# Three sage layers in one block, own products two tiles ahead, moments first and gathers ahead of factors

### What is the reference?

```python
x, src, dst, edge_attr_64 = _rec_inputs()        # x: 10000 x 512 f32, dst sorted, 2500 edges
h = jnp.maximum(_layernorm(x, axis=-1), 0.0)
x = x + _L1_gnn_ref(h, src, dst, L1_gnn_W_self, L1_gnn_W_neigh, L1_gnn_b)
...
def _L1_gnn_ref(x, src, dst, W_self, W_neigh, b):
    n = x.shape[0]
    deg = jax.ops.segment_sum(jnp.ones_like(dst, dtype=x.dtype), dst, num_segments=n)
    deg = jnp.maximum(deg, 1.0)[:, None]
    h = x
    for l in range(3):
        h_neigh = jax.ops.segment_sum(h[src], dst, num_segments=n) / deg
        rst = h @ W_self[l] + h_neigh @ W_neigh[l] + b[l]
        rst = jax.nn.relu(rst)
        nrm = jnp.sqrt(jnp.sum(rst * rst, axis=-1, keepdims=True))
        h = rst / jnp.maximum(nrm, 1e-12)
    return h
```

### Which lines change?

The three layers share one block and one set of tiles. A layer waits, tile by tile, for the last use of each buffer in the layer before. The next layer's own weights are loaded once the last own product is done, its bias after the last product has been scaled, its neighbours' weights at the end of SyncE's program for the layer. In layers 0 and 1, TensorE does own products two tiles (AHEAD) before the neighbours' products and edge sums. The gathered rows have three buffers for two, the gather lags one step less and stands before the factors in GpSimd's step, and the moments of gathered rows are the first stage of VectorE's step in place of the last.

```diff
+AHEAD = 2
...
         def load(self, sp, t, kind):
             b = t.buf(self.n)
+            if self.like and isinstance(t.t, int) and t.t < self.n:
+                sp.wait_ge(self.like.s_added, ET)
...
         def clear(self, dve, *others):
             for ap in others:
                 nc.vector.memset(ap, 0.0)
+            if self.like:
+                dve.wait_ge(self.like.s_on, ET)
...
         def gather(self, pool, e):
             b = e.buf(self.nm)
+            if self.like and e.t < self.nm:
+                pool.wait_ge(self.like.s_lo, ET)
             wait_count(pool, self.s_lo, e.t + 1 - self.nm)
...
-            sums = EdgeSums(ctx, phase, h_d[l] if l else x1_d, MEAN, scale_in, 2, halves, ps_a, normed=l == 0)
+            self.sums = EdgeSums(ctx, phase, h_d[l] if l else x1_d, MEAN, self.scale_in, 3, halves, self.ps_a,
+                                 normed=l == 0, like=before.sums if before else None)
...
+            def next_weights(v):
+                if after and isinstance(v.t, int) and v.t == NT - 2:
+                    sp.wait_ge(self.s_own, 1)
+                    after.load_weights(sp)
...
+                if after and isinstance(v.t, int) and v.t == NT - 1:
+                    sp.wait_ge(self.s_r, NT)
+                    after.load_bias(sp)
...
-                    pipeline(sp, NT, (FT - 3, edge_load), (2, store), (3, turn), edges=(edge_load,), loop_end=LOOP_END)
-                    for b in range(4):
-                        sp.wait_ge(turn_out[b], 16 * ((NT + 3 - b) // 4))
-                for b in range(nh):
-                    sp.wait_ge(h_out[b], 16 * ((NT + nh - 1 - b) // nh))
+                pipeline(sp, NT, (0, next_weights), (FT - 3, edge_load), (2, store), (3, turn), edges=(edge_load,),
+                         loop_end=LOOP_END)
+                sp.wait_ge(self.s_mm, NT)
+                after.load_neighbour_weights(sp)
...
-                             (FT - 2, edge_factors), (FT - 3, edge_gather),
+                         (FT - 4, edge_gather), (FT - 2, edge_factors),
...
-                    pipeline(pool, NT, *node_stages, (FT - 3, edge_gather), edges=(edge_gather,), loop_end=LOOP_END)
+                pipeline(pool, NT, *node_stages, (FT - 4, edge_gather), edges=(edge_gather,), loop_end=LOOP_END)
...
-                    pipeline(dve, NT, (0, z_sum), (FT - 2, edge_add), (0, length), (0, clamp), (2, lo_rows),
-                             (FT - 2, edge_lo), (FT - 3, edge_moments), edges=edges, loop_end=LOOP_END)
+                pipeline(dve, NT, (FT - 3, edge_moments), (0, z_sum), (FT - 2, edge_add), (0, length), (0, clamp),
+                         (2, lo_rows), (FT - 2, edge_lo), edges=edges, loop_end=LOOP_END)
...
-                pe.wait_ge(s_w, 32)
+            pe.wait_ge(self.s_w, 16)
...
-                pipeline(pe, NT, (0, project), *turns, (FT - 2, edge_sums), edges=(edge_sums,), loop_end=LOOP_END)
+                pipeline(pe, NT, (0, own), (AHEAD, neighbours), (FT - 2 + AHEAD, edge_sums), edges=(edge_sums,),
+                         loop_end=LOOP_END)
...
-    for l in range(3):
-        sage_layer(l)
+    sage_layers()
```

More of the change, by code:

```diff
@@ L1221, in _, with last_use, __init__ @@
                     of_end(s, FINISH - 1, lambda q: carry(q, 1))
+    def last_use(n, b):
+        return NT - 1 - (NT - 1 - b) % n
     class Carry:
[L1230 to L1233, removed]
+        def __init__(self, ctx, phase, n=2, like=None):
+            self.n, self.like = n, like
+            self.w0 = like.w0 if like else [sb(ctx, f"{phase}_w0{b}", [P, P]) for b in range(n)]
+            self.on = like.on if like else [sb(ctx, f"{phase}_on{b}", [P, C]) for b in range(2)]
             self.s_zero, self.s_added, self.s_on = sems(phase, "zero added on")
@@ new lines, in gnn_program, with __init__, halves, takes_over @@
+    class SageLayer:
+        def __init__(self, ctx, l, shared, before):
+            self.l, self.before, self.final = l, before, l == 2
+            phase = f"s{l}"
+            self.scale_in = SCALE_LN if l == 0 else SCALE_UNIT
+            self.scale_out = SCALE_LN if self.final else SCALE_UNIT
+            self.unit = f"self{l}"
+            self.w, self.wn, self.bias = shared["w"], shared["wn"], shared["bias"]
+            self.ps_z, self.ps_t, self.ps_a, self.junk = (shared[n] for n in ("ps_z", "ps_t", "ps_a", "junk"))
+            self.en, self.em, self.rn, self.aT = (shared[n] for n in ("en", "em", "rn", "aT"))
+            self.f = sb(ctx, f"{phase}_f", [P, 1])
+            rows, others = shared["rows"], shared["others"]
+            if self.final:
+                self.g, self.x1, self.h3 = rows[0:2], others, rows[2:4]
+                self.turned = self.h3
+                self.x_in, self.x_out, self.norm = pair(phase, "xin", 4), pair(phase, "xout", 4), Norm(ctx, f"{phase}_norm")
+            else:
+                self.g = self.turned = rows
+                self.halves16 = [t[:, :].bitcast(F16) for t in others]
+                self.turn_out = pair(phase, "turnout", 4)
+            self.ng = self.nh = len(self.g)
+            (self.s_w, self.s_wn, self.s_bias, self.s_f, self.s_own, self.s_mm, self.s_r, self.s_en, self.s_em, self.s_rn,
+             self.s_h, self.s_turn, self.s_hi, self.s_lo, self.s_x2, self.s_h3, self.s_slot, self.s_slot_i) = sems(
+                phase, "w wn bias f own mm r en em rn h turn hi lo x2 h3 slot sloti")
+            self.s_turned = self.s_h3 if self.final else self.s_h
+            self.h_out = pair(phase, "hout", self.nh)
+            def halves(e):
+                t = self.aT[e.buf(2)]
+                return tuple(t[:, k * D:(k + 1) * D].rearrange("p (c n) -> p c n", c=C) for k in range(2))
+            self.sums = EdgeSums(ctx, phase, h_d[l] if l else x1_d, MEAN, self.scale_in, 3, halves, self.ps_a,
+                                 normed=l == 0, like=before.sums if before else None)
+            if l == 0:
+                self.dst_sf = sb(ctx, "s0_dst_sf", [P, ET])
+        def takes_over(self, v, n):
+            return self.before is not None and isinstance(v.t, int) and v.t < n
+        def rows_stored(self, eng, b):
+            eng.wait_ge(self.h_out[b], 16 * ((NT + self.nh - 1 - b) // self.nh))
+        def rows_turned(self, eng, b):
+            eng.wait_ge(self.turn_out[b], 16 * ((NT + 3 - b) // 4))
+        def load_weights(self, sp):
+            sp.dma_start(self.w[:, :], split_d[self.unit][:, :]).then_inc(self.s_w, 16)
+        def load_bias(self, sp):
+            sp.dma_start(self.bias[:, :], wide(bsage[self.l])).then_inc(self.s_bias, 16)
+        def load_neighbour_weights(self, sp):
+            sp.dma_start(self.wn[:, :], split_d[f"neigh{self.l}"][:, :]).then_inc(self.s_wn, 16)
+        def sync(self, sp, after):
+            def next_weights(v):
+                if after and isinstance(v.t, int) and v.t == NT - 2:
+                    sp.wait_ge(self.s_own, 1)
+                    after.load_weights(sp)
+            def edge_load(e):
+                self.sums.load(sp, e)
+            def load_x(v):
+                b = v.buf(4)
+                if self.takes_over(v, 4):
+                    self.before.rows_turned(sp, b)
+                wait_count(sp, self.x_out[b], 16 * v.uses(4))
+                sp.dma_start(self.x1[b][:, :], slot_rows(x1_d, v.t)).then_inc(self.x_in[b], 16)
+            def store_x2(v):
+                b = v.buf(4)
+                sp.wait_ge(self.s_x2, v.t + 1)
+                sp.dma_start(slot_rows(x2_d, v.t), self.x1[b][:, :]).then_inc(self.x_out[b], 16)
+            def store(v):
+                b = v.buf(self.nh)
+                if after and isinstance(v.t, int) and v.t == NT - 1:
+                    sp.wait_ge(self.s_r, NT)
+                    after.load_bias(sp)
+                sp.wait_ge(self.s_turned, v.t + 1)
+                sp.dma_start(slot_rows(h_d[self.l + 1], v.t), self.turned[b][:, :]).then_inc(self.h_out[b], 16)
+            def turn(v):
+                b = v.buf(4)
+                sp.wait_ge(self.s_lo, v.t + 1)
+                sp.dma_start_transpose(
+                    slots16[:, bass.ds(v.t * 2 * D, 2 * D)].rearrange("p (c n) -> p c n", n=P),
+                    self.halves16[b]).then_inc(self.turn_out[b], 16)
+            if self.final:
+                pipeline(sp, NT, (FT - 3, edge_load), (3, store_x2), (5, store), (1, load_x), edges=(edge_load,),
+                         loop_end=LOOP_END)
+                for b in range(self.nh):
+                    self.rows_stored(sp, b)
+                for b in range(4):
+                    sp.wait_ge(self.x_out[b], 16 * ((NT + 3 - b) // 4))
+            else:
+                pipeline(sp, NT, (0, next_weights), (FT - 3, edge_load), (2, store), (3, turn), edges=(edge_load,),
+                         loop_end=LOOP_END)
+                sp.wait_ge(self.s_mm, NT)
+                after.load_neighbour_weights(sp)
+        def gpsimd(self, pool):
+            def factor(v):
+                b = v.buf(2)
```

(239 more changed lines are left out.)

194 lines of the change are left out of this document (15 added, 179 removed).

### What did one profiled run look like?

The page is one execution under the profiler, slowest core; times in us unless marked ns, Lnnn a source line. Parts: engine busy times, 40 slices in busy tenths (PEclk is TensorE's granted clock), DMA queues, the critical chain, the costliest instruction groups (busy, mean ns, idle before and its releaser), DMA issues. The chain is left out here.

```text
span 2973.6 us, 45046 instructions
## 1 busy us (share of the span) xinstructions
PE 2450.1 (82%) x13328; PEld 1425.9 (48%) x13328; DVE 1950.1 (66%) x4623; ACT 1531.0 (51%) x2250; POOL 1195.6 (40%) x1984
## 2 busy tenths in 40 slices
PE   0146898889887999799997987979999998899964
PEld 0134555434343445344453545756666665344443
DVE  8754788668665886599875444648888888223333
ACT  8144676345333543255433774648888877222270
POOL 3645775426332332255554541104444444001145
PEclk9998999999998999899998998989999999899976
DMA  5063453368765888666654322223333344101177
GB/s 193 19 246 103 146 160 117 105 160 205 147 123 132 203 189 153 154 224 220 198 182 161 100 80 94 82 87 111 126 114 126 128 143 139 48 0 48 50 254 301
DMA packets 379310, 414.16 MB, mean 139 GB/s; under 512 B 198240, under 2 KB 237573, under 8 KB 376206
## 3 DMA queue, kind: packets, MB, share of 16 engines
q1 hardware_dynamic: 350510, 337.43, 38.1%
q0 software_dynamic: 28640, 74.78, 8.6%
HBM read 172.55 MB, written 198.32 MB: 125 GB/s over the span
## 5 line engine op out<-in xcount | busy, mean ns | idle before, releaser
L217 PE MATMUL s_ps_z<-s_w,slots 128*128 128x512 f16 x2844 | 642.9, 383 | 42.1 <-DMA s_bias<-in_L_gnn_b 42.1
L217 PEld LDWEIGHTS s_ps_z<-s_w,slots 128*128 128x128 f16 (+1 forms) x2844 | 280.2, 99 | 361.4 <-DMA s_bias<-in_L_gnn_b 43.3
L1571 ACT ACTIVATE s_g<-s_g,s_rn 128x512 f32<-128x512 f32 x237 | 170.0, 717 | 287.9 <-POOL s_rn L1461 287.9
L1461 POOL TENSOR_TENSOR s_rn<-s_em,minus_half 128x1 f32<-128x1 f32 x237 | 178.5, 753 | 253.1 <-DVE s_em L1515 244.6
L1500 DVE SCALAR_TENSOR_TENSOR s_g<-s_ps_z,s_f,s_bias 128x512 f32<-128x512 f32 x237 | 178.0, 751 | 138.0 <-PE s_ps_z L217 129.7
L2427 PE MATMUL z_ps_z<-slots,z_w 128*128 128x512 f16 (+1 forms) x960 | 212.3, 381 | 8.8 <-DMA z_w<-split_root 8.8
L2294 PE MATMUL u_ps_z<-slots,u_w 128*128 (+2 forms) x1920 | 215.6, 273 | 0.0
L2294 PEld LDWEIGHTS u_ps_z<-slots,u_w 128*128 128x128 f16 x1920 | 187.0, 98 | 22.2
L2396 DVE BATCH_NORM_STATS2 z_stats<-slots 128x6 f32<-128x512 f32 (+1 forms) x76 | 52.2, 687 | 186.7 <-ACT slots L2413 186.7
L1508 DVE SCALAR_TENSOR_TENSOR s_junk<-s_g 128x512 f32<-128x512 f32 x237 | 164.6, 695 | 4.1
L217 PE MATMUL s_ps_z<-s_wn,s_aT 128*128 128x512 f16 x720 | 165.2, 379 | 0.0
(11 more groups left out here) (393 smaller groups left out, 5684.7 us busy)
## 6 DMA issues: line engine op xcount, KB each, us to landing
h_rows<-s_g SPq DMA_DIRECT2D x158, 256.0 KB
x_rows<-q_x SPq DMA_DIRECT2D x79, 256.0 KB
s_x<-x_rows SPq DMA_DIRECT2D x79, 256.0 KB
x_rows<-s_x SPq DMA_DIRECT2D x79, 256.0 KB
h_rows<-s_h SPq DMA_DIRECT2D x79, 256.0 KB
u_x<-x_rows SPq DMA_DIRECT2D x79, 256.0 KB
x_rows<-u_x SPq DMA_DIRECT2D x79, 256.0 KB
h_rows<-u_h SPq DMA_DIRECT2D x79, 256.0 KB
```

The costliest lines, as they stand in the source:

```text
L217: ins = nc.tensor.matmul(out_ap, a(c), w[:, part * size + c * n:part * size + (c + 1) * n], start=first and c == 0 and m == 0, stop=stop a ...
L1461: nc.gpsimd.tensor_tensor(out=rn[b][:, :], in0=em[b][:, :], in1=minus_half[:, :], op=POW).then_inc(s_rn, 1)
L1571: nc.scalar.activation(g[b][:, :], g[b][:, :], ACT.Relu, scale=rn[v.buf(2)][:, 0:1]).then_inc(s_h, 1)
```

### What were the times without the change?

| what | us |
|---|---|
| median of 3 runs | 2948.03 |
| the profiled execution | 2975.29 |
| its span in the profile | 2973.6 |
| TensorE matmul busy in the span | 2450.1 |
| VectorE busy | 1950.1 |
| ScalarE busy | 1531.0 |
| GpSimd busy | 1195.6 |

### Did it help?

The edit saved 1.0% of the run time.

The changed kernel takes 2915.68 us (median of five runs, 2911.42 to 2926.17) beside 2948.03 us (2941.91 to 2951.95): 0.9898 of the time before, 95% interval 0.9875 to 0.9921. The prediction of 2917 us, with its range of 2900 to 2931 us, holds.

The account below looks back on a forecast made before the run. Bounds: a latency loop in layer 0's last 20 tiles, TensorE's wait for weights and bias between layers, elsewhere TensorE's products. Sum: 2 - 18 - 11 - 4 = -31 us, so 2917 us, range 2900 to 2931.

Parts of the forecast that it names:

- The claim that layer 0 would gain nothing: Last 20 tiles of layer 0: 8.0 us a tile, 19 times, about 7 us lost, about 5 returned.
- The joint of layers 0 and 1: Into layer 1: weights load under the last products, giving some 18 us with the half-clock start.
- The joint of layers 1 and 2: Into layer 2, which follows VectorE's 21.5 us gap: later bias and rows of x keep about half, 11 us won.
- The zones of layers 1 and 2: Zone starts in layers 1 and 2 become smoother and give 4 us.
- The feared way to slower: Moments first in VectorE's step wait for late rows: 19 turns take 2 us more each, 2955 us; slower 0.03.

### Why was the prediction right?

**The main cause.** The kernel became 32 us faster mainly because the next layer's weights load under the last products of the layer before, so that TensorE no longer stands still between the sage layers. Its waits for weights and bias fell from 42.1 us in three to 7.9 us in one, and VectorE's gap between two layers from 21.1 and 21.5 us to 7.7 and 7.3 us. Joining the three layers into one block alone, with the edge stages as before, brought the time from 2950.5 to 2928.6 us; putting the weights' load back to the end of SyncE's program, with all else changed, gave 26 to 28 us back (2943.9 us) and TensorE waited 13.2 us again.

**The claim that layer 0 would gain nothing** held. The prediction read a loop of latencies there, 7.61 us per zone tile, and said that moving VectorE's moments out of it would not shorten it, since the gather moved in: it waits for the low half that frees its buffer, and the factors of the current tile queue behind it on GpSimd. It expected 8.0 us a step; the trace shows 8.05. Layer 0 as a whole took 315.4 us in place of 314.3, where 2 us of loss were forecast, about 7 lost in the steps and 5 returned. Nearly all that returned came from the end, though earlier gathers at the start were to help: the first low half of the edge sums came 2.6 us later (161.84 us after the layer's first own product, 159.27 before), the last two steps, with no gather left ahead of the factors, took 5.72 and 6.07 us, and from the last low half to the last scaled product it took 3.5 us in place of 7.7. With the two stages of GpSimd swapped back, and nothing else, the step fell to 6.07 us, layer 0 to 280.2 us and the kernel to 2885.1 us. So the rest of the change (the moments at the head of the step, the third buffer, the gather a step earlier and the products ahead) could have won 34 us in layer 0, and the gather's place ahead of the factors took them; which of these parts the 34 us hang on was not tried.

The Trainium skill, page "DMA: Bandwidth & Descriptors", section "SWDGE vs HWDGE vs iDMA", says that DMAs issued on GpSimd have their descriptors computed by a program on one of its cores. That fits the traces, which do not show what the engine computes: a gather of layer 0 holds GpSimd for a median of 1.03 us before, 1.01 us after and 1.01 us with the two stages swapped back, and what follows in its program starts only behind that.

**The joint of layers 0 and 1** was forecast to give 18 us with the start at the lower clock. The gap of VectorE gave 13.4 us and the first 59 tiles of layer 1 gave 3.5 us, 16.9 together. Before, TensorE restarted at a granted clock of 0.50 after 16.1 us without work; now it shows 1.00 through the joint. The Trainium skill, page "TensorE: Matmul & The Clock Gate", section "Loop structure matters more than you think", says that a loop nest decides whether matmuls keep the clock, and asks for DMA to overlap with back-to-back products; the rows of this joint agree. What the lower clock alone cost there was not taken apart from the wait.

**The joint of layers 1 and 2** was sized too small, 11 us for 14.3. Forecast was that late bias and late rows of x would keep half of the gap. A third of the gap is left: of its 7.3 us VectorE waits 2.2 us for the bias. The 3.1 us for the rows of x fall behind the gap, into layer 2's first 59 tiles, which are 1.0 us longer; gap and tiles together gave 13.2 us. That layer 2 follows VectorE held: TensorE, free of its wait for weights, waited 6.5 us at this place for rows to transpose.

**The zones of layers 1 and 2** were put at 4 us in all and gave 4.2 and 2.1 us. The edge stages' part of the change (products ahead, third buffer, earlier gather and the new order of the edge stages), put alone into the kernel of three blocks, shows nearly the same zones (117.4 and 127.05 us, for 117.13 and 127.05) and is worth 4.3 us of the whole kernel.

**The sum.** Forecast were 31 us, and the medians differ by 32.4 us; that these are so close is partly luck. The sage layers became 35.3 us shorter between the two traces, 4 us more than forecast, and some 3 us that the forecast did not have were lost behind them, where the next block starts later (last section). The layers joined alone gave 21.9 us and the edge stages' part alone 4.3, together 26.2; the remaining 6 us need both. With the layers joined alone TensorE still waited 6.6 us for weights at the two joints, where only one tile's neighbours' products followed the last own product. With own products two tiles ahead, three tiles' neighbours' products and a tile's sums follow it, and the wait is gone. The traces put the excess there: with its joint, layer 1 became 21.1 us shorter, for 16.7 and 1.6 with either part alone, and layer 2 15.3 us, for 8.7 and 3.5, which leaves 2.8 and 3.1 us.

**The feared way to slower**, moments at the head of VectorE's step that wait for late rows, did not come about: in the whole of the sage layers VectorE waited once, for 0.3 us, for gathered rows of layer 0.

### What carries over to other kernels?

Before taking a stage out of a loop of latencies (a chain over several engines that must end once before the next tile can run it), list what takes its place: on an engine that works in order, a stage that waits for the end of the loop puts everything queued behind it into the loop. Between two layers with weights of their own, look at when the load can be issued rather than at the barrier; the room is the work that TensorE still has after the last use of the old weights, and doing own products ahead makes that room.

### What did the runs show of the hardware that was not expected?

The block that follows the sage layers starts later behind the joined layers. The timeline of its first gather, before and then after (in brackets GpSimd's idle time and what ended it):

```profile
1601.87 1.03 POOL L1703 DMA_INDIRECT e_m<-h_rows,src_s  x1 [5.69 <-POOLq L165]
```

```profile
1551.76 1.03 POOL L1819 DMA_INDIRECT e_m<-h_rows,src_s  x1 [8.87 <-POOLq L166]
```

GpSimd is idle for 8.87 us in place of 5.69 (8.84 with the layers joined alone, 5.74 with the edge stages' part alone in three blocks), and TensorE's wait at the start of that block is 17.8 us after and 14.4 before. From VectorE's last scaled product of layer 2 to this gather it takes 17.4 us in all four kernels with joined layers and 14.2 to 14.3 us in both with three blocks. The line that ended the idle time is the barrier of all engines behind the clearing of the layers' semaphores. That takes back 3 us of the gain, and with it the traces meet the timed gains: 35.3 - 3.1 = 32.2 us for 32.4 of the whole change, and 25.4 - 3.1 = 22.3 us for 21.9 of the joined layers alone. Why the start is later was not tried.
